# Local attention: the maxima of its last four head groups become rows by one-column matmuls and a copy instead of a transpose and small DMAs

### Which function is being tuned?

```python
scores = jnp.einsum('bthd,bshd->bhts', q, k_win) * (1.0 / math.sqrt(hd))
allowed = (j <= i) & (j >= i - WINDOW)                 # WINDOW = 64
scores = jnp.where(allowed, scores, jnp.finfo(scores.dtype).min)
probs = jax.nn.softmax(scores, axis=-1)
window_out = jnp.einsum('bhts,bshd->bthd', probs, v_win).reshape(B, T_dec, D_MODEL)
combined = jnp.concatenate([linear_out, window_out], axis=-1)
return residual + combined @ Wout
```

### What does the change do?

In the local attention the groups (1, 0) to (1, 3) go from "shift" to "row", as the groups (0, 0) to (0, 3) already are. For these four groups: four transposes, four VectorE copies and eight small DMAs are gone; 32 matmuls (128x97 weights, 128 columns of identity) and eight ScalarE copies of 1x512 take their place. The shared rotation of banks gets eight entries instead of four. The counts that `rows_in` gives to SyncE's side loads become zero. The causal layer is not touched.

```diff
 FIRST_LEAD, LEAD_STEP = 4, 3
 AT_ONCE = tuple((g, q) for g in range(2) for q in range(4))
-AT_ONCE_NEAR = ((0, 0), (0, 1), (0, 2), (0, 3))
+AT_ONCE_NEAR = AT_ONCE
 
 
 def shift_tokens(jobs_of, g, q):
 
     if (g, q) not in (AT_ONCE if jobs_of is causal_ring_jobs else AT_ONCE_NEAR):
         return [("shift", g, q)]
     return [("row", g, q, i) for i in CHUNKS[g] if i or jobs_of is causal_ring_jobs]
```

### What did one profiled run look like?

The page is one execution under the profiler, slowest core; times in us unless marked ns, Lnnn a source line. Parts: engine busy times, 40 slices in busy tenths (PEclk is TensorE's granted clock), DMA queues, the critical chain, the costliest instruction groups (busy, mean ns, idle before and its releaser), DMA issues.

```text
span 373.6 us, 7606 instructions; the slowest of 8 cores (369.2 to 373.6 us)
## 1 busy us (share of the span) xinstructions
PE 343.4 (92%) x2861; PEld 235.3 (63%) x2861; DVE 243.3 (65%) x557; ACT 201.1 (54%) x349; POOL 126.2 (34%) x197
## 2 busy tenths in 40 slices
PE   5998899998999999899999978999889999989995
PEld 1556444444444444459887765777657878878994
DVE  5467888877898996118566755673228693497841
ACT  1372066568776667984344469647326444345460
POOL 4465001204452444111303555539403200233560
PEclk9999899999999999999999999999999998999999
DMA  7449999670000000000008999444840000000000
GB/s 227 133 64 123 127 129 114 204 264 0 2 3 0 2 2 1 2 2 4 1 2 89 105 112 111 143 160 168 273 178 2 0 2 1 3 0 2 0 30 28
DMA packets 16345, 26.24 MB, mean 70 GB/s; under 512 B 2538, under 2 KB 11690, under 8 KB 15538
## 3 DMA queue, kind: packets, MB, share of 16 engines
q1 hardware_dynamic: 16246, 25.76, 35.7%
q10 hardware_dynamic: 64, 0.01, 0.0%
HBM read 16.49 MB, written 0.53 MB: 46 GB/s over the span
## 4 chain that ended last, share of the span: by engine, by line
PE 73%; DVE 12%; ACT 7%; issue 4%; DMA 2%; POOL 2%; POOLq 0%; DVEq 0%; ACTq 0%
PE banks L824 11%; PE banks L800 9%; PE banks L763 7%; PE banks L266 7%; PE banks L737 4%; PE banks L303 4%; PE banks L1234 4%; DVE nmx_causal L1067 3%; PE banks L754 3%; PE banks L761 3%; PE banks L1900 2%; PE banks L2203 2%; PE banks L849 2%; DMA qs_window<-parts_window 2%; PE banks L835 2%
## 5 line engine op out<-in xcount | busy, mean ns | idle before, releaser
L1067 DVE TENSOR_REDUCE nmx_causal<-banks 128x1 f32<-128x512 f32 (+5 forms) x136 | 80.5, 633 | 13.2 <-PE banks L763 12.9
L951 ACT ACTIVATE probs_causal<-banks 128x640 f32<-128x640 f32 (+3 forms) x84 | 64.6, 798 | 22.1 <-PE banks L800 21.8
L763 PE MATMUL banks<-ks_causal,qs_causal 96*128 96x512 bf16 (+6 forms) x176 | 50.4, 336 | 1.5 <-DVE nmx_causal L1067 0.6
L800 PE MATMUL banks<-qs_causal,ks_causal 97*128 97x256 bf16 (+4 forms) x256 | 41.2, 270 | 1.2 <-ACT probs_causal L951 1.0
L824 PE MATMUL banks<-probs_causal,v_causal 128*17 128x256 f32 (+4 forms) x512 | 39.0, 377 | 1.4 <-ACT oT_causal L962 1.2
L671 POOL TENSOR_SCALAR_AFFINE_SELECT probs_causal<-probs_causal 128x512 f32<-128x512 f32 (+3 forms) x24 | 13.2, 549 | 71.6 <-ACT probs_causal L951 71.5
L800 PEld LDWEIGHTS banks<-qs_causal,ks_causal 97*128 97x128 bf16 (+1 forms) x256 | 21.9, 100 | 14.4 <-ACT probs_causal L951 5.8
L763 PEld LDWEIGHTS banks<-ks_causal,qs_causal 96*128 96x128 bf16 (+1 forms) x176 | 15.7, 100 | 19.4 <-DVE nmx_causal L1067 10.7
L671 POOL TENSOR_SCALAR_AFFINE_SELECT probs_window<-probs_window 128x512 f32<-128x512 f32 (+1 forms) x40 | 21.5, 547 | 18.4 <-ACT probs_window L951 16.7
L893 ACT ACTIVATE qs_causal<-banks 1x512 bf16<-1x512 f32 (+1 forms) x20 | 10.4, 542 | 26.5 <-PE banks L775 26.2
L1067 DVE TENSOR_REDUCE nmx_window<-banks 128x2 f32<-128x384 f32 x32 | 17.4, 557 | 9.9 <-PE banks L763 9.2
(11 more groups left out here) (259 smaller groups left out, 746.1 us busy)
## 6 DMA issues: line engine op xcount, KB each, us to landing
ks_causal<-parts_causal SPq DMA_DIRECT2D x24, 137.6 KB
fs_weighted<-in_fside SPq DMA_DIRECT2D x4, 616.0 KB, 3.7
raw_ff<-in_L_xattn_w SPq DMA_DIRECT2D x2, 1024.0 KB, 8.4
qs_causal<-parts_causal SPq DMA_DIRECT2D x24, 72.0 KB
qs_window<-parts_window SPq DMA_DIRECT2D x24, 64.0 KB, 4.9
ks_window<-parts_window SPq DMA_DIRECT2D x12, 99.2 KB
xk_causal<-in_x_keys SPq DMA_DIRECT2D x2, 512.0 KB, 4.7
wk_folded<-in_L_xattn_wk SPq DMA_DIRECT2D x1, 1024.0 KB, 7.0
```

The costliest lines, as they stand in the source:

```text
L763: ins = pe.matmul(bk[base:base + rows, c:c + m], qs[q][0:KR, h, query:query + rows], ks[q][0:KR, h, key:key + m], start=cover is None, sto ...
L800: ins = pe.matmul(banks[0:nk, at + side, o:o + n], ks[q][0:kr, 2 * pair + side, key:key + nk], qs[q][0:kr, 2 * pair + side, q0:q0 + n], st ...
L951: ins = act.activation(dst, src, ACT.Exp, scale=DH ** -0.5)
L1067: dve.tensor_reduce(dst, src, AX.X, ALU.max, negate=True).then_inc(ring.done["v"], 1)
```

### How fast was the old version?

| what | value |
|---|---|
| median of 3 runs | 375.34 us (374.55 to 377.4) |
| profiled execution | 375.29 us; span of its slowest core 373.6 us |
| spans of the 8 cores | 369.2 to 373.6 us |
| PE (TensorE matmul) busy | 343.4 us, 92% |
| DVE (VectorE) busy | 243.3 us, 65% |
| ACT (ScalarE) busy | 201.1 us, 54% |
| POOL (GpSimd) busy | 126.2 us, 34% |
| chain that ended last | PE 73%, DVE 12%, ACT 7%, issue 4%, DMA 2%, POOL 2% |

### What was expected?

The prediction took TensorE's work and waits as the bound: +1.2 us of matmuls and +1.2 us of bank waits make +2.4 us, about +1.8 us after absorption by later waits. It forecast 377.1 us, range 374.4 to 380.0.

### Did it help?

The edit cost 0.92% of the run time.

The changed kernel takes 378.24 us (median) against 375.21 us for the kernel before, measured beside it. The ratio is 1.0092, with a 95% interval of 1.0077 to 1.0107: 0.9% slower, about 3.4 us. The cores' spans of the profiled execution are 372.5 to 375.7 us (before: 369.2 to 373.6 us).

The account below looks back on a forecast made before the run.

Parts of the forecast that it names:

- TensorE is the limit here: Where the change acts, in 240 to 244 us, TensorE is busy 3.99 of 4.00 us at the full granted clock.
- the matmuls would cost 1.2 us: On TensorE, 32 small matmuls replace four transposes in four local-attention groups: 4 x (0.44 - 0.13) = +1.2 us.
- the second bank, held until ScalarE gets to it, would cost 1.2 us: TensorE stands 0.39 us for banks emptied behind ScalarE's exponentials, in two to four of four groups: +0.8 to +1.6 us.
- ScalarE and VectorE come out about even: Per group, ScalarE swaps 1.20 us of DMA issues for 1.07 us of row copies; VectorE is spared a 0.23 us copy.
- the latency of the small DMAs was hidden: Rows are made well ahead of the scores that need them, so ending the small DMAs' latency gives nothing back.
- the earlier side loads don't matter: SyncE's side loads, no longer held by small DMAs, may start earlier; counted as nothing, as not seen on the path.
- The 3 us that the forecast held possible the other way: ScalarE, freed from issues and waits, delivers exponentials sooner and earlier side loads help the next layer: 374.0 us; no separate chance.
- later waits absorb 0.6 us: Waits later in the kernel absorb some of the +2.4 us sum, leaving about +1.8 us.
- The two terms: TensorE's added matmul time, +1.2 us, and its waits for banks that ScalarE empties, +1.2 us, together +2.4 us.

### Why the forecast came out at about half the cost, and which step of it failed

The forecast was +1.8 us, 377.1 us: 1.2 us of TensorE's time for 32 small matmuls in place of four transposes, 1.2 us of standing for banks that ScalarE empties, and 0.6 us taken off because later waits would absorb some. The time measured is 378.24 us, +3.4 us by the ratio, inside the forecast's range (374.4 to 380.0 us), but almost twice the forecast's +1.8 us.

The main cause of the slowdown is the rows themselves: with the row matmuls and copies put into the old order of work the kernel took 1.0091 times the time of before, while with the transposes in the new order it took 1.0009 times. They cost on TensorE's path in two ways of about equal size. Take the stretch between one early row group and the last output matmul of the local layer, on cores whose clock stays at 1.00 and with no stop of all engines that the profile leaves unexplained. It takes 56.94 us with transposes in the new order, 58.13 us with eight matmuls in one bank and one copy, and 59.53 us with the two banks and two copies of the change: 1.2 us and 1.4 us.

- That TensorE is the limit here: right. It is busy 3.95 of 4.00 us in 240 to 244 us of core 0 after the change, and much of what was put on it came out as time.
- That the matmuls would cost 1.2 us: near in size where a group has one bank, but the 1.19 us measured there have one ScalarE copy in them. In the first changed group 0.38 us of it are matmuls and about 0.2 us a stand for that copy; in the third the whole came to 0.03 us. So it isn't a price per group that can be added or taken off. Doubling the 32 matmuls brought 0.53 us in an undisturbed stretch, and cutting them to eight, with short copies, saved 0.32 us beyond what short copies alone had saved. TensorE either works or stands for the same banks, and the one hides the other.
- That the second bank, held until ScalarE gets to it, would cost 1.2 us in stands of 0.39 us in two to four groups: near in size, measured as 1.40 us for the second bank with its copy, but not by the forecast's working. The 0.39 us were read from the row of a weight load. On core 0 of the kernel before, the matmul beside it shows 0.16 us, and the starts of the matmuls are 0.40 us apart where 0.09 us is usual, so about 0.3 us was lost:

```profile
221.90 0.25 PE L761 MATMUL banks<-near,identb 128*128 128x192 bf16 x1
...
221.99 0.25 PE L763 MATMUL banks<-ks_window,qs_window 96*128 96x192 bf16 x1
...
222.39 0.26 PE L761 MATMUL banks<-near,identb 128*128 128x192 bf16 x1 [0.16 <-ACT qs_window L893]
```

After the change only the first of the four groups has such stands of any length (0.38 us, then 0.28 us for a weight load); the second has 0.16 us for a weight load, and the other two have no row of TensorE that names the copies. That the sum came near 1.2 us is in part luck. Cutting the copies from 1x512 to 1x32 took 0.96 us off the stretch. Two of three banks in the hands of one group cost something even when the work in them is small: with two matmuls and short copies the next maximum job waited 0.25 us for VectorE's reduction. A transpose with a second, nearly empty bank behind ScalarE's DMA issues made the kernel 1.26% slower than before.

- That ScalarE and VectorE come out about even and the latency of the small DMAs was hidden: nothing speaks against it. VectorE's busy time fell by 0.5 us, and no row of the kernel before shows TensorE waiting for those DMAs.
- That the earlier side loads don't matter: right for the time of the kernel. With the transposes kept and only that wait taken out the ratio was 1.0005 (0.9982 to 1.0027), though TensorE stood 0.4 to 1.1 us on four of the eight cores. The 3 us that the forecast held possible the other way, given back by these loads and by a freed ScalarE, did not come.
- That later waits absorb 0.6 us: wrong, and this is the step that failed. The two terms alone sum to 2.4 us. Against transposes in the same order the rows put 2.59 us between the two marks in the new order, and 2.97 us (59.16 - 56.19) in the old one, so nothing was taken off. Time is hidden here, as the doubled matmuls show, but no row gave 0.6 us for it; it was a discount without evidence, on an engine with 0.01 us of idle time in 4.00 us. Without it the forecast would still have been 1.0 us short of the 3.4 us; why the rows cost 0.4 us more between the marks in the old order than in the new, and 0.4 us more in the whole kernel than between the marks (3.4 against 2.97 us), stays open.
- Not in the forecast at all: the new interleaving. It moves the local layer's last output matmul by another 0.75 us (56.94 - 56.19) with the transposes, in part because a pair of the next layer's matmuls (0.43 us) now comes ahead of it, but the whole kernel only by 0.1%, within its uncertainty.

On rotation of banks, the Trainium skill (Perfetto Trace Analysis, section "Matmuls" under "Optimizing Tensor Performance") says: "Independent matmul groups should rotate through different PSUM banks so the ACT/DVE evacuation of one overlaps the next group's matmuls". The trace agrees and shows the limit of it: with three banks, two in the hands of ScalarE, the overlap ends and TensorE stands 0.38 us.

The same page (section "Transposes") advises a transpose instead of a standard matmul for a logical transpose. The trace agrees as far as one transpose holds off the next job by 0.06 us and the eight matmuls in its place by 0.44 us. That is 0.055 us for each matmul, so what is saved here lies in the number of instructions; no run compares one transpose with one standard matmul for the same result.

### What carries over to other kernels?

In a rotation of few banks, count entries and the time that each is held, beside the instructions that fill it: an entry emptied by an engine whose list is full of long work costs the filling engine a stand, however small the entry is. On an engine without idle time don't discount an added cost as "absorbed" unless a row shows the wait that would take it. And where work and waits hide one another, cutting or doubling one of them measures the difference, not its price; change the number of entries and the work in separate runs.

### What did the hardware show beside this?

With the side loads issued earlier, some cores stood with nothing in the profile that held them. In the run with the matmuls twice the windows of core 7 (us, busy us of PE, PEld, DVE, ACT, POOL with counts, granted clock, DMA share, GB/s) read:

```profile
240.00:242.00 2.00, 1.73 (x29) 1.27 (x27) 0.99 (x3) 1.64 (x3) 0.00 (x0) 1.00 0.97 291
242.00:244.00 2.00, 0.00 (x0) 0.00 (x0) 0.00 (x0) 0.00 (x0) 0.00 (x0) 1.00 0.31 113
244.00:246.00 2.00, 1.90 (x19) 1.86 (x19) 0.00 (x0) 1.06 (x2) 0.00 (x0) 0.60 0.05 18
246.00:248.00 2.00, 2.00 (x13) 1.78 (x12) 0.96 (x3) 0.67 (x2) 0.00 (x0) 0.54 0.03 8
```

and its timeline of TensorE:

```profile
244.10 1.40 PE L775 MATMUL banks<-identb,nmb_window 128*97 128x128 bf16 x14 [2.37 <-issue]
```

The DMA engines were 0.97 busy, then no engine ran anything for 2 us, and nothing that the profile shows held them. When TensorE came back its granted clock was 0.60 and 0.54, so between its levels of 2.4 and 1.2 GHz and close to the lower. This stretch took 65.60 us on this core, against 60.06 us on core 3. Such stands of TensorE, of 0.2 to 2.4 us, appeared between 232 and 262 us on two to four of the eight cores in all six experiments with early loads, and on none in the kernel before and in the two experiments whose loads still waited. One of the six differs from the kernel before by the early loads alone, and four of its cores had them. In the profiled execution of the changed kernel one core had one, of 0.6 us on core 2, and its stretch was 59.93 us; the other seven had none and took 59.51 to 59.53 us, so the stands are not needed to explain the result. That the loads delay the fetching of instructions is a guess from the coincidence; no run isolates it.

The Trainium skill (TensorE: Matmul & The Clock Gate, section "HAM oscillation — how this bites in real kernels") describes TensorE being throttled again across waits, so that the next piece of work starts slow. The trace agrees: clock 1.00 before the pause, 0.60 behind it.

A clock of 0.51 to 0.76 in the window from 220 to 224 us was seen on one or more cores in every run, in kernels with and without the change; this is why single cores, and not the slowest one, are compared above.
